# A graph-attention layer on one core: the first group's support moved between the two passes, mask sums in four column groups, another plan of row pieces, a wider spacing of each group's closing steps

## Chip, core and metric

The kernel runs on one core of a Trainium2 chip. The metric is device time in microseconds (us), the time of one launch on that core. Three runs of the kernel before gave 1388.2, 1388.37 and 1390.24 us, median 1388.37.

## The reference, cut to what matters

N = 4096 nodes with 128 features each, three attention heads, a dense 4096 x 4096 f32 matrix `adj` with few nonzeros (its diagonal `d` is used apart, and taken out of the matrix in the products). All is f32.

```
A = adj with its diagonal set to 0
support = A @ x                              # one product with the whole matrix
edge = GRU(support, x)
for each head k:
    hW = x @ W[k];  hp = (A>0) @ hW;  hm = (A<0) @ hW
    e_plus, e_minus = leaky_relu([hp,hm] @ a[k]), leaky_relu([hm,hp] @ a[k])
    att = softmax over each row of (e_plus[j] where A>0, e_minus[j] where A<0)
    sum += (att * A) @ hW
node = GRU(sum / 3, x)
out = layernorm(x + d * edge + d * node)
```

## The kernel before, in words

The matrix is read three times: as 128 column chunks of 512 KB in pass one, as row pieces for the softmax statistics, and as the same 128 chunks again in pass two. Nodes are taken in 8 **groups** of 512 columns (`W`); a chunk is two tiles of 128 rows by 512 columns, so a group has 16 chunks (`PAIRS`). Chunks go through a ring of six buffers (`RING`).

The order of work is written out by hand. Every engine (SyncE, which issues all transfers; TensorE; VectorE; ScalarE; GpSimd) runs the same list of 438 **slots** in order and does in each what `slot_work` or its own loop names for it. Engines keep step only through semaphores, so an engine may run some slots ahead of another.

- **Pass one** (slots 0 to 127, one chunk each). ScalarE makes the sign of the chunk (`signs`, L478) into one of four mask buffers, VectorE the mask of negative entries (`lower_mask`, L788). TensorE adds the chunk into the group's support (`support`, L618: two f32 products of 128x128 by 128x512, which the profile counts as two instructions each), then sums both masks over the rows against 32 columns of split attention vectors (`mask_sums`, L628: four bf16 products, stationary 128x32, moving 128x512). The two masks use two different sets of 32 columns of the array; both tiles of a chunk use the same two sets. In group 0 `u_columns` (L636) makes those vectors, four times. GpSimd zeroes the diagonal blocks (L451). After a group, in the slots of the next one, `finish` turns the sums into logit parts (q = 3 to 9: L653, L487, L800, L659, L804), spreads them to all partitions through memory (SyncE, L339 and L342), and computes the edge GRU from the support (q = 4: L483; q = 7 and 9: six f32 products, L667 to L673; ScalarE L493 to L499; VectorE L817 to L828), whose result SyncE stores (L346). At the end VectorE sets a flag for whether the matrix has negative entries (L812); every engine branches on it at slot 138 (`BRANCH`).
- **Rows** (from slot 25). `EARLY` and `LATE` plan pieces (tile, first column, width) with a start slot and a pace; `plan_rows` gives each piece's three units (one per head) a slot. VectorE makes a mask of the holes of a piece (L844), then per unit the logits and their running extreme (`row_unit`, L859); ScalarE takes the exponentials two slots later (`row_exps`, L514, preceded in wide pieces by a one-column shift, L512). SyncE loads a piece up to six slots ahead, once VectorE has made the holes of the piece two before it (L333). `merge_sums` closes a group of rows, and SyncE spreads the result to all partitions (`neg_max_bc`, L389); before the first of these it waits until all edge results are stored (L385).
- **Between the passes** (slots 128 to 157) run the last group's `finish` and row units.
- **Pass two** (from slot 158, one step per tile, 32 steps per group). ScalarE makes three weight tiles (`step_weights`, L534), VectorE multiplies them with the chunk (`step_products`, L963), TensorE adds three products (`step`, L692). There are three sets of buffers (`SETS`), so an engine leads the next by at most three steps. Row units go on along with steps 0 to 210.
- **Tail of a group**, in the steps of the next group: VectorE scales the sums (step 2, L986), TensorE mixes the heads (3, L716, and L700 to L702), ScalarE copies (5, L561), TensorE makes the gates (6, L722 to L724), ScalarE r, z, n (8, 9, 12), VectorE L995 to L1003 (10, 13), TensorE turns the result (15, L707), VectorE normalises (17 and 21), GpSimd takes the root (L456), SyncE stores (22). The steps are literal numbers in each engine's `tail`.

Of the kernel before, what the change touches and what calls it, by code (L numbers as in the profile page):

```python
# [13 lines left out]
P = 128  # L14
# [6 lines left out]
SLOTS, BLOCK, BLOCKS = 3, 1024, 6  # L21
# [19 lines left out]
PRE = 30  # L41
# [4 lines left out]

EARLY = (
    (25, 1.6, [(t, 0, 512) for t in range(6)]),  # L50
    (42, 0.88, [(t, 0, 1024) for t in range(6, 11)]),
    (58, 0.88, [(t, 512, 1024) for t in range(6)]),
    (74, 0.88, [(t, 1024, 1024) for t in range(6, 11)]),
    (90, 0.88, [(t, 1536, 1024) for t in range(6)]),
    (106, 0.85, [(t, 0, 2048) for t in range(11, 15)]),
    (128, 0.5, [(t, 0, 2048) for t in range(15, 18)]),
    (139, 2 / 3, [(t, 2560, 1536) for t in range(4)]),
    (152, 2 / 3, [(4, 2560, 1536), (5, 2560, 1536)]),
)
LATE = ([(t, 2048, 2048) for t in range(6, 18)]  # L60
        + [(t, c, 2048) for t in range(18, TILES) for c in (0, 2048)])
LATE_RATE = 0.885
# [3 lines left out]
def plan_rows():  # L66
    pieces, slot_of = [], []
    for start, rate, group in EARLY + ((FIRST, LATE_RATE, LATE),):
        at = 0.0
        for tile, c0, width in group:  # L70
            pieces.append((tile, c0, width))
            for _ in range(HEADS):
                slot_of.append(start + int(at))
                at += rate * width / 1024
    return pieces, slot_of
# [41 lines left out]
ROW_LOAD = [-1, -1] + [max(UNIT_SLOT[(p - 2) * HEADS] + 1, UNIT_SLOT[p * HEADS] - 6) for p in range(2, len(ROWS))]  # L117
# [3 lines left out]
LAST, EARLIER = GROUPS - 1, 8  # L121

# [9 lines left out]
def gnn_kernel(nc, x, x_t, adj, adj_t, w, w_t, a_t, edge_wih, edge_whh, node_wih, node_whh,  # L132
# [11 lines left out]
    with whole:  # L144
# [26 lines left out]
        half_logits = logits[:, :].rearrange("p (s j) -> p s j", s=SLOTS)  # L171
# [19 lines left out]
        with ExitStack() as one:  # L191
# [10 lines left out]
            row_pick_sb = sb1("row_pick_sb", [2 * UCOLS, CROWS])  # L202
            pm_sb = sb1("pm_sb", [2 * UCOLS, 2, W])
# [25 lines left out]
        scratch, eminus = heads[:, 0, :], heads[:, 1, :]  # L229
# [5 lines left out]
        u_input, eye_loaded, setup_loaded = sem("u_input"), sem("eye_loaded"), sem("setup_loaded")  # L235
        x_loaded, xt_loaded = [sem(f"x_loaded{i}") for i in range(STARTS)], [sem(f"xt_loaded{i}") for i in range(STARTS)]
# [38 lines left out]
        def chunk_place(n):  # L275

            return divmod(n % A_SLOTS, PAIRS)
# [5 lines left out]
        def wait_chunk(eng, n):  # L283
            g, q = chunk_place(n)
            if holds_diagonal(n):
                eng.wait_ge(chunk_clean, 2 * GROUPS * (n // A_SLOTS) + 2 * g + q % 2 + 1)
# [3 lines left out]
        def finish_at(slot):  # L290

            if slot < PAIRS:
                return None, None
            if slot < A_SLOTS:
                return slot // PAIRS - 1, slot % PAIRS
            if slot < A_SLOTS + PAIRS - 1:
                return GROUPS - 1, slot - A_SLOTS + 1
            return None, None

# [13 lines left out]
        with nc.Block() as block:  # L313
# [10 lines left out]
            def _(sp):  # L324
# [11 lines left out]
                def finish(g, q):  # L336
# [3 lines left out]
                    if q == 7:  # L340
                        sp.wait_ge(e_stored, 16 * (g + 1))
                        sp.dma_start(neg_e_bc[:, :, columns(g)], neg_e_dram[0:HEADS, columns(g)].partition_broadcast(P))\  # L342
                          .then_inc(bc_loaded[g], 16)
                    if q == 14:
                        sp.wait_ge(edge_made, g + 1)
# [15 lines left out]
                def slot_work(slot, negative):  # L361
                    if 1 <= slot <= A_SLOTS:
                        sp.wait_ge(chunk_done, slot)
                        load_chunk(slot + RING - 1)
                    fg, fq = finish_at(slot)
                    if fg is not None:
                        finish(fg, fq)
                    g, s = step_at(slot)
                    if g is not None and slot > FIRST and s % 2 == 0:
                        n = A_SLOTS + (slot - FIRST) // 2 - 1 + RING  # L370
                        if n < 2 * A_SLOTS:
# [31 lines left out]
                    if tg is not None and ts == 22:  # L403
# [6 lines left out]
                for i in range(STARTS):  # L410
                    n, t = N // STARTS, TILES // STARTS
                    sp.dma_start(x_sb[:, i * t:(i + 1) * t, :], x_tiles[:, i * t:(i + 1) * t, :]).then_inc(x_loaded[i], 16)
# [719 lines left out]
```

## Time and profile before

| | |
|---|---|
| median of three runs | 1388.37 us |
| profiled execution, its own time | 1389.27 us |
| its span, first to last instruction | 1387.5 us |
| mean granted TensorE clock, share of full speed | 0.950 |
| TensorE, VectorE, ScalarE busy | 1186.2, 1135.5, 1080.1 us |
| moved by the transfers | 235 MB |

Times in the trace count from the first instruction. Busy time is the union of an engine's instructions; a busy TensorE may still run two products at once in different columns of its array. "L692" is line 692 of the kernel before.

### The profile page before, as it was taken

The page shows a single profiled execution, that of the slowest core. Times are in us where ns is not written, and L with a number is a line of the kernel's source. Part 1 is how long each engine was busy: PE and PEld are TensorE (multiplying, and loading weights), DVE is VectorE, ACT ScalarE, POOL GpSimd, SP SyncE. Part 2 cuts the span into 40 slices and gives each one's busy share as a digit, 9 for nine tenths or more (in the row PEclk, how much of TensorE's full clock was granted, in tenths as well). Part 3 has the DMA queues.
Part 4 walks back from the last instruction along what each step waited for, and adds up shares of the span by engine and source line. Part 5 has one row for each costly group of instructions (what it writes and reads, how often), then busy time and mean ns, then how long its engine had stood idle before and what let it go on. Part 6 is the DMA issues. An engine that isn't in the chain of part 4 may idle for free.

```text
span 1387.5 us, 10708 instructions
## 1 busy us (share of the span) xinstructions
PE 1186.2 (85%) x3144; PEld 482.2 (35%) x3144; DVE 1135.5 (82%) x1355; ACT 1080.1 (78%) x1623; POOL 81.6 (6%) x77
## 2 busy tenths in 40 slices
PE   6899999999970378888898798889788887889996
PEld 3333333333320133334333233333333333344443
DVE  1126767877888999999999999998999899897673
ACT  2347678878977899988988889887897889886760
POOL 0000000000010000100010000001000030020010
PEclk8899999999985699999999999999999999999999
DMA  9567778887873335344353344334343444324310
GB/s 283 177 204 248 263 245 283 268 267 271 274 255 124 127 147 189 122 172 150 129 194 106 131 173 159 126 140 167 127 148 141 152 141 154 115 84 147 110 54 8
DMA packets 73761, 235.01 MB, mean 169 GB/s; under 512 B 12208, under 2 KB 21808, under 8 KB 67680
## 3 DMA queue, kind: packets, MB, share of 16 engines
q1 hardware_dynamic: 73696, 234.28, 48.5%
q8 instruction: 24, 0.39, 0.1%
q14 instruction: 41, 0.34, 0.1%
HBM read 229.86 MB, written 4.39 MB: 169 GB/s over the span
## 4 chain that ended last, share of the span: by engine, by line
PE 41%; ACT 25%; DVE 18%; issue 13%; DMA 1%; SPq 0%; DVEq 0%; POOLq 0%; POOL 0%; ACTq 0%
PE ps_all L618 17%; ACT weights L534 16%; PE ps_all L692 12%; ACT logits L514 8%; DVE products L963 8%; DVE logits L859 6%; PE ps_all L628 5%; PE ps_all L643 2%; PE ps_all L716 1%; DVE holes L844 1%; PE ps_all L645 1%; PE ps_all L702 1%; DVE heads L986 1%; ACT shift L512 1%; PE ps_all L659 0%
## 5 line engine op out<-in xcount | busy, mean ns | idle before, releaser
L692 PE MATMUL ps_all<-products,x_sb 128*128 128x512 f32 x1536 | 712.2, 616 | 164.8 <-DVE products L963 164.0
L534 ACT ACTIVATE weights<-neg_max_bc,e_col 128x512 f32<-128x512 f32 x768 | 485.9, 708 | 18.2 <-DVE products L963 16.2
L963 DVE TENSOR_TENSOR products<-weights,chunks 128x1536 f32<-128x1536 f32 x256 | 446.6, 1765 | 63.7 <-ACT weights L534 41.4
L692 PEld LDWEIGHTS ps_all<-products,x_sb 128*128 128x128 f32 x1536 | 290.6, 195 | 576.9 <-issue 384.6
L514 ACT ACTIVATE logits<-logits,shift 128x2048 f32<-128x2048 f32 (+1 forms) x159 | 310.8, 1954 | 5.2
L859 DVE CUSTOM_DVE_ANT_0 logits<-holes,neg_e_bc,neg_max 128x2048 f32<-128x2048 bf16 (+2 forms) x147 | 280.3, 1915 | 10.7 <-issue 9.1
L618 PE MATMUL ps_all<-chunks,x_sb 128*128 128x512 f32 x512 | 259.9, 631 | 5.3 <-DMA row_pick_sb<-in_row_pick 5.3
L859 DVE CUSTOM_DVE_ANT_0 logits<-holes,neg_e_bc 128x2048 f32<-128x2048 bf16 (+2 forms) x96 | 174.6, 1824 | 14.7 <-DMA neg_e_bc<-neg_e 13.6
L478 ACT ACTIVATE masks<-chunks 128x1024 bf16<-128x1024 f32 x128 | 129.8, 1044 | 59.8 <-PE ps_all L628 31.4
L618 PEld LDWEIGHTS ps_all<-chunks,x_sb 128*128 128x128 f32 x512 | 90.5, 195 | 126.7 <-issue 126.5
L788 DVE TENSOR_SCALAR masks<-masks 128x1024 bf16<-128x1024 bf16 x128 | 54.5, 432 | 76.1 <-ACT masks L478 76.0
L451 POOL TENSOR_TENSOR chunks<-chunks,keep_sb 128x128 f32<-128x128 f32 x64 | 62.0, 991 | 723.9 <-DMA chunks<-in_adj_t 723.9
L514 ACT ACTIVATE logits<-logits,row_shift 128x1024 f32<-128x1024 f32 (+1 forms) x84 | 87.7, 1045 | 20.6 <-DVE row_shift L835 20.5
L628 PE MATMUL ps_all<-masks,u_all 128*32 128x512 bf16 x512 | 80.4, 395 | 7.6 <-DVE masks L788 7.6
L844 DVE TENSOR_SCALAR holes<-row_sb 128x2048 bf16<-128x2048 f32 (+3 forms) x81 | 81.1, 1001 | 1.2
L512 ACT ACTIVATE shift<-neg_max 128x1 f32<-128x1 f32 x159 | 30.8, 194 | 58.9 <-DVE neg_max L859 58.5
L456 POOL TENSOR_TENSOR rstd<-var_eps,minus_half 128x4 f32<-128x4 f32 x8 | 19.3, 2418 | 577.6 <-DVE var_eps L1021 577.6
L628 PEld LDWEIGHTS ps_all<-masks,u_all 128*32 128x32 bf16 x512 | 14.8, 95 | 103.5 <-issue 73.5
L561 ACT ACTIVATE mix<-ps_all 128x512 f32<-128x512 f32 x8 | 4.8, 597 | 53.9 <-PE ps_all L716 53.9
L514 ACT ACTIVATION_READ_ACCUMULATOR logits<-logits,shift 128x1 f32 x159 | 29.6, 186 | 0.0
L775 DVE COPY u_rest<-ps_all 128x48 f32<-128x48 f32 x4 | 0.8, 208 | 33.6 <-PE ps_all L636 33.6
L643 PE MATMUL ps_all<-st_sb,wg 128*128 128x512 f32 x48 | 27.2, 650 | 0.0
(95 smaller groups left out, 456.9 us busy)
## 6 DMA issues: line engine op xcount, KB each, us to landing
chunks<-in_adj_t SPq DMA_DIRECT2D x256, 512.0 KB, 3.4
row_sb<-in_adj SPq DMA_DIRECT2D x47, 1024.0 KB, 5.6
row_sb<-in_adj SPq DMA_DIRECT2D x22, 512.0 KB, 4.8
neg_e_bc<-neg_e SPq DMA_DIRECT2D x8, 768.0 KB, 8.1
neg_max_bc<-stats SPq DMA_DIRECT2D x8, 768.0 KB, 4.7
scale_bc<-stats SPq DMA_DIRECT2D x8, 768.0 KB, 4.9
row_sb<-in_adj SPq DMA_DIRECT2D x6, 768.0 KB, 4.4
x_sb<-in_x SPq DMA_DIRECT2D x4, 512.0 KB, 8.5
```

What stands on the lines that cost most here:

```text
L451: ins = nc.gpsimd.tensor_tensor(own, own, keep_sb[:, :], ALU.mult)
L478: nc.scalar.activation(masks[:, n % MASKS, 0, :, :], chunks[:, n % RING, :, :], ACT.Sign).then_inc(signs_ready, 1)
L514: nc.scalar.activation(slot, slot, ACT.Sigmoid, bias=own, scale=-1.0, accum_out=expsum[:, PLACE[p], tile, k:k + 1]).then_inc(logits_used, 1)
L534: return nc.scalar.activation(weight, neg_max_bc[:, g % 2, k, :], ACT.Sigmoid, bias=e_col[:, column:column + 1])
L618: nc.tensor.matmul(ps_s[g % 2], x_sb[:, t, :], chunks[:, n % RING, j, :], start=(t == 0), stop=(t == TILES - 1))
L628: last = nc.tensor.matmul(ps_pm[g % 2][m * UCOLS:(m + 1) * UCOLS, :], u_all[:, t, :], masks[:, n % MASKS, m, j, :], start=(t == 0), stop=( ...
L643: last = nc.tensor.matmul(dst, wg[:, i, first * H:(first + 1) * H], moving, start=True, stop=rest is None)
L692: last = nc.tensor.matmul(ps_u[g % 2][k], x_sb[:, s, :], products[:, c % SETS, k, :], start=(s == 0), stop=(s == TILES - 1))
L788: nc.vector.tensor_scalar(masks[:, n % MASKS, 1, :, :], masks[:, n % MASKS, 0, :, :], 0.0, None, ALU.is_lt)\
L844: nc.vector.tensor_scalar(holes[:, 0:width], row_sb[:, p % 2, 0:width], 0.0, MASKED, ALU.is_le, ALU.mult)\
L859: nc.vector.tensor_tensor_reduce(out=logits[:, LOGIT_AT[u] * BLOCK:LOGIT_AT[u] * BLOCK + width], in0=holes[:, 0:width], in1=neg_e_bc[:, k, ...
L963: nc.vector.tensor_tensor(own, weights[:, c % SETS, :, :], slot.unsqueeze(1).broadcast_to([P, HEADS, W]), ALU.mult)\
```

## The change

The support of group 0 is no longer summed in pass one: its 16 chunks are loaded a second time after pass one (`again_at`, two chunks in each of slots 129 to 136), so there are 272 chunk loads in place of 256, and group 0's edge GRU moves from the slots of group 1 to slots 137 to 147 (`edge`, split off from `finish`). `x`, the gate weights and the diagonal are loaded later. The four mask products of a chunk go to four sets of 32 columns; the copy and the small product that adds them up (L653) are 128 rows deep in place of 64. `finish` runs two slots earlier. Rows have another plan (84 pieces in place of 81), with pacing by column and a term per piece. Pass two begins at slot 154. A group's tail steps move from (2, 3, 5, 6, 8, 9, 10, 12, 13, 15, 17, 21, 22) to (2, 3, 9, 10, 16, 17, 18, 22, 23, 25, 28, 31, 31), but for the last group.

Counted from the two plans, rows go so (columns count each head):

| | slots 0 to 127 | up to pass two | pass two |
|---|---|---|---|
| before | 96 units, 101376 columns, 32 pieces, 17.3 MB | 27 units, 46080 columns, 9 pieces | 120 units, 245760 columns, 40 pieces |
| after | 91 units, 115712 columns, 31 pieces, 20.4 MB | 26 units, 34816 columns, 8 pieces | 135 units, 242688 columns, 45 pieces |

```diff
-PRE = 30
+PRE = 26
 FIRST = A_SLOTS + PRE
...
+AGAIN = A_SLOTS + 1
+COLUMN_CHUNKS = A_SLOTS + PAIRS
...
 EARLY = (
...
+    (25, 1400, [(t, 0, 512) for t in range(6, 16)]),
+    (41, 1400, [(t, 0, 1024) for t in range(16, 22)]),
+    (57, 1400, [(t, 0, 1536) for t in range(4)]),
+    (73, 1400, [(t, 0, 2048) for t in range(22, 25)]),
+    (89, 1400, [(t, 512, 2048) for t in range(6, 9)]),
+    (105, 1400, [(t, 512, 2048) for t in range(9, 12)]),
+    (121, 1400, [(0, 1536, 2048)]),
+    (127, 2600, [(t, 1536, 2048) for t in range(1, 4)]),
+    (138, 2600, [(t, 3584, 512) for t in range(4)]),
+    (142, 1800, [(4, 0, 2048), (5, 0, 2048)]),
 )
...
+LATE_RATE = 1410
...
+            for k in range(HEADS):
+                at += (width / 2 + 120) / rate if k == 0 else 0
                 slot_of.append(start + int(at))
-                at += rate * width / 1024
+                at += (width + 64) / rate
...
+TAIL = dict(zip(TAIL_STEPS, (2, 3, 9, 10, 16, 17, 18, 22, 23, 25, 28, 31, 31)))
+LAST_TAIL = dict(zip(TAIL_STEPS, (2, 3, 5, 6, 8, 9, 10, 12, 13, 15, 17, 21, 22)))
...
         def finish_at(slot):
+            if PAIRS <= slot < A_SLOTS + PAIRS - 2:
+                return slot // PAIRS - 1, slot % PAIRS + 2
             return None, None
+
+        def edge_at(slot):
+            g, q = finish_at(slot)
+            last = slot - (AGAIN + PAIRS // 2) + 4
+            return ([(g, q)] if g else []) + ([(0, last)] if 4 <= last <= 14 else [])
...
+        def again_at(slot):
+            i = 2 * (slot - AGAIN)
+            return (i, i + 1) if 0 <= i < PAIRS else ()
...
+                    for i in again_at(slot - 1):
+                        sp.wait_ge(support_done, i + 1)
+                        load_chunk(A_SLOTS + i + RING)
...
                 for g in range(GROUPS + 1):
-                    first = A_SLOTS + g * PAIRS + 2 * g
-                    if 0 < g and 4 * g > 18:
-                        root(g - 1)
                     if g < GROUPS:
-                        clean(first)
-                        clean(first + 1)
-                    if 0 < g and 4 * g <= 18:
+                        clean(COLUMN_CHUNKS + g * PAIRS + 2 * g)
+                        clean(COLUMN_CHUNKS + g * PAIRS + 2 * g + 1)
+                    if g > 0:
                         root(g - 1)
...
                     for j in range(2):
-                        t = 2 * q + j
                         for m in range(2):
-                            last = nc.tensor.matmul(ps_pm[g % 2][m * UCOLS:(m + 1) * UCOLS, :], u_all[:, t, :], masks[:, n % MASKS, m, j, :],
-                                                    start=(t == 0), stop=(t == TILES - 1), skip_group_check=True)
+                            first = (2 * j + m) * UCOLS
+                            last = nc.tensor.matmul(ps_pm[g % 2][first:first + UCOLS, :], u_all[:, 2 * q + j, :], masks[:, n % MASKS, m, j, :],
+                                                    start=(q == 0), stop=(q == PAIRS - 1), skip_group_check=True)
...
                 for slot in range(ALL_SLOTS):
+                    if PAIRS <= slot < A_SLOTS:
+                        support(slot)
                     if slot < A_SLOTS:
-                        support(slot)
                         mask_sums(slot)
-                    if slot == first_step(GROUPS) - EARLIER + 2:
+                    for i in again_at(slot):
+                        support(A_SLOTS + i)
+                    if slot == first_step(GROUPS) - EARLIER + 5:
                         last_early()
```

## Rows read from the trace of the kernel before

**Rows 1.** Busy time by stage: stretch, length, each engine's busy us (instructions), clock, DMA.

```profile
0.00:74.10 74.10, 57.69 (x199) 24.81 (x199) 14.15 (x55) 21.56 (x21) 3.96 (x13) 0.86 0.71 229
74.10:398.50 324.40, 324.35 (x1050) 111.92 (x1050) 225.42 (x437) 242.28 (x350) 19.33 (x28) 1.00 0.77 261
398.50:468.85 70.35, 11.03 (x24) 5.18 (x24) 62.69 (x79) 52.84 (x85) 0.00 (x0) 0.58 0.47 158
468.85:1238.00 769.15, 655.12 (x1518) 276.86 (x1518) 736.52 (x684) 676.11 (x1030) 47.44 (x28) 0.97 0.39 143
1238.00:1387.50 149.50, 138.02 (x354) 63.40 (x354) 96.73 (x103) 87.31 (x140) 10.85 (x9) 0.98 0.24 83
```

**Rows 2.** TensorE timeline in pass one: start us, us, what, count.

```profile
119.82 0.61 PE L628 MATMUL ps_all<-masks,u_all 128*32 128x512 bf16 x4
120.36 1.98 PE L618 MATMUL ps_all<-chunks,x_sb 128*128 128x512 f32 x4
122.27 0.61 PE L628 MATMUL ps_all<-masks,u_all 128*32 128x512 bf16 x4
```

**Rows 3.** L628 alone in one slot: stretch, length, PE, PEld, clock, DMA share, GB/s.

```profile
205.12:205.14 0.02, 0.01 (x2) 0.01 (x2) 1.00 1.59 614
...
205.35:205.37 0.02, 0.02 (x4) 0.00 (x0) 1.00 0.00 0
```

**Rows 4.** Group 0, TensorE timeline: a support product, the last mask sum.

```profile
49.62 3.78 PE L618 MATMUL ps_all<-chunks,x_sb 128*128 128x512 f32 x4
...
73.48 0.61 PE L628 MATMUL ps_all<-masks,u_all 128*32 128x512 bf16 x4
```

**Rows 5.** Busy time by stretch, as in rows 1: the first 25 us, the last group.

```profile
0.00:25.00 25.00, 14.27 (x43) 6.91 (x44) 4.90 (x22) 5.71 (x6) 2.04 (x9) 0.86 0.93 311
351.50:397.80 46.30, 46.30 (x151) 16.00 (x150) 36.26 (x49) 36.58 (x48) 6.34 (x8) 1.00 0.81 280
```

**Rows 6.** TensorE timeline: an edge GRU's first four products, and what follows them.

```profile
188.25 1.13 PE L643 MATMUL ps_all<-st_sb,wg 128*128 128x512 f32 x2
...
191.79 1.88 PE L618 MATMUL ps_all<-chunks,x_sb 128*128 128x512 f32 x4
```

**Rows 7.** Timeline between the passes: start us, us, what [idle before, releaser].

```profile
397.84 0.61 PE L628 MATMUL ps_all<-masks,u_all 128*32 128x512 bf16 x4
...
419.24 0.14 DVE L812 TENSOR_SCALAR negative_int<-ps_all 1x1 int32<-1x1 f32 x1
...
423.31 0.75 DVE L817 SCALAR_TENSOR_TENSOR g_arg<-ps_all,bias,g_r 128x512 f32<-128x512 f32 x1 [3.93 <-issue]
...
468.85 1.76 DVE L963 TENSOR_TENSOR products<-weights,chunks 128x1536 f32<-128x1536 f32 x1 [2.53 <-ACT weights L534]
```

**Rows 8.** Groups by shape, VectorE and ScalarE: count, busy us, mean ns, idle before.

```profile
L859 DVE CUSTOM_DVE_ANT_0 logits<-holes,neg_e_bc,neg_max 128x2048 f32<-128x2048 bf16 x78 | 183.6, 2353 | 1.2 <-issue 0.3
L859 DVE CUSTOM_DVE_ANT_0 logits<-holes,neg_e_bc,neg_max 128x1536 f32<-128x1536 bf16 x18 | 31.9, 1815 | 0.2
...
L844 DVE TENSOR_SCALAR holes<-row_sb 128x2048 bf16<-128x2048 f32 x47 | 57.8, 1229 | 0.2
L859 DVE CUSTOM_DVE_ANT_0 logits<-holes,neg_e_bc 128x512 f32<-128x512 bf16 x18 | 12.1, 685 | 8.0 <-DMA neg_e_bc<-neg_e 7.8
L514 ACT ACTIVATE logits<-logits,shift 128x2048 f32<-128x2048 f32 x141 | 282.4, 2003 | 4.6
```

**Rows 9.** Transfers by line: queue, count, KB each, median us from issue to landing.

```profile
neg_max_bc<-stats SPq DMA_DIRECT2D x8, 768.0 KB, 4.7
...
edge_out<-g_edge SPq DMA_DIRECT2D x8, 256.0 KB, 4.5
```

**Rows 10.** Waits from 468.9 to 1238 us: who for whom, total us, times, longest.

```profile
DVE products L963 <- ACT weights L534: 30.5, 22, 3.5
...
ACT mix L561 <- PE ps_all L716: 26.1, 6, 5.3
```

**Rows 11.** VectorE timeline in pass two, in the tail of the fifth group.

```profile
1080.87 1.76 DVE L963 TENSOR_TENSOR products<-weights,chunks 128x1536 f32<-128x1536 f32 x1 [3.52 <-ACT weights L534]
```

More of the change, by code:

```diff
@@ L116, with tail_plan @@
 MERGE = [UNIT_SLOT[u] + LAG for u in LAST_UNIT]
-ROW_LOAD = [-1, -1] + [max(UNIT_SLOT[(p - 2) * HEADS] + 1, UNIT_SLOT[p * HEADS] - 6) for p in range(2, len(ROWS))]
+ROW_LOAD = [15, 16] + [max(UNIT_SLOT[(p - 2) * HEADS] + 1, UNIT_SLOT[p * HEADS] - 6) for p in range(2, len(ROWS))]
 LAST, EARLIER = GROUPS - 1, 8
+TAIL_STEPS = ("scale", "sum", "mix", "gates", "r", "z", "arg", "n", "node", "turn", "norm", "rest", "store")
+TAIL = dict(zip(TAIL_STEPS, (2, 3, 9, 10, 16, 17, 18, 22, 23, 25, 28, 31, 31)))
+LAST_TAIL = dict(zip(TAIL_STEPS, (2, 3, 5, 6, 8, 9, 10, 12, 13, 15, 17, 21, 22)))
+def tail_plan(g):
+    return LAST_TAIL if g == LAST else TAIL
 def first_step(g):
@@ L226, in gnn_kernel @@
             rstd = sb2("rstd", [P, GTILES])
-        scratch, eminus = heads[:, 0, :], heads[:, 1, :]
+        half_logits = logits[:, 0:SLOTS * ROWHALF].rearrange("p (s j) -> p s j", s=SLOTS)
+        scratch, eminus = (logits[:, (SLOTS * ROWHALF + i * PART):(SLOTS * ROWHALF + (i + 1) * PART)] for i in range(2))
         row_whole = row_sb[:, :, :].rearrange("p s j -> p (s j)")
@@ L402, in slot_work @@
                     tg, ts = tail_at(slot)
-                    if tg is not None and ts == 22:
+                    if tg is not None and ts == tail_plan(tg)["store"]:
                         sp.wait_ge(normed, tg + 1)
@@ L457, in root @@
                       .then_inc(rstd_ready, 1)
-                for n in range(A_SLOTS):
+                for n in range(COLUMN_CHUNKS):
                     if holds_diagonal(n):
@@ L578, in slot_work @@
                         finish(fg, fq)
+                    for eg, eq in edge_at(slot):
+                        edge(eg, eq)
                     g, s = step_at(slot)
@@ L617, in support @@
                         t = 2 * q + j
-                        nc.tensor.matmul(ps_s[g % 2], x_sb[:, t, :], chunks[:, n % RING, j, :], start=(t == 0), stop=(t == TILES - 1))
+                        ins = nc.tensor.matmul(ps_s[g % 2], x_sb[:, t, :], chunks[:, n % RING, j, :], start=(t == 0), stop=(t == TILES - 1))
+                    if n >= A_SLOTS:
+                        ins.then_inc(support_done, 1)
                 def mask_sums(n):
@@ L719, in tail @@
                             state_gates(g, gates)
-                    if s == 6:
+                    if s == at["gates"]:
                         pe.wait_ge(mix_copied, g + 1)
@@ L754, in _ @@
                         finish(fg, fq)
+                    for eg, eq in edge_at(slot):
+                        edge(eg, eq)
                     g, s = step_at(slot)
@@ L1040, in slot_work @@
                         finish(fg, fq)
+                    for eg, eq in edge_at(slot):
+                        edge(eg, eq)
                     g, s = step_at(slot)
```

180 lines of the change are left out of this document (93 added, 87 removed).

## The prediction, as written before the result was known

> **What bounds the kernel now.** I read the busy time by stage first, cut at the slots' own borders [rows 1]. In the first 74 us no engine is full and the granted clock is 0.86: TensorE starts and stops. From 74.1 to 398.5 us TensorE is busy without a gap at full clock, VectorE for 225 and ScalarE for 242 of 324 us: this stage goes at TensorE's pace. From 398.5 to 468.85 TensorE is nearly idle and VectorE carries the time. From 468.85 to 1238 VectorE is busy 736.5 of 769 us, with 32.6 us idle in all. The end is TensorE's again, 138 of 149.5 us.
>
> Second, TensorE's timeline in pass one gives the pitch [rows 2]: one slot is 122.27 - 119.82 = 2.45 us, of which the support takes 122.27 - 120.36 = 1.91 and the mask sums 0.54. Third, the mask sums alone [rows 3]: two products start together and the other two 0.23 us later. So two sets of columns already work at once; the second pair waits for the first.
>
> Fourth, the start [rows 4, 5]: group 0 ends with the mask sum of slot 15, at 74.1, and the transfers are at 0.93 of their time, 311 GB/s, in the first 25 us. Fifth, the waits of pass two [rows 10, 11]: VectorE's only wait worth a name is for ScalarE's weights, 30.5 us in 22 pieces; ScalarE itself waits 26.1 us for the mixed heads, in six tails. The longest pieces, as [rows 11], lie in the tails, about three to a tail.
>
> The sum is made against the profiled execution, 1389.27 us (span 1387.5), 0.9 us over the median; I do not correct for that. A measurement of this kernel can tell about 0.2%, near 3 us, from no change.
>
> **Part by part.**
>
> *Group 0 without its support.* It loses 16 times 1.91 = 30.6 us of TensorE, so 74.1 becomes 43.5 if all else stands. What is late next is the transfers: 16 chunks (8.4 MB), 2.1 MB of transposed x, about half of x and some small things, 11.8 MB at 311 GB/s [rows 5], 38 us. ScalarE, busy 21.6 us there [rows 1], hides behind that. Bounds 38 and 50 (the same bytes at 240 GB/s); I take 43, near what subtraction gives: **-31.1**. Against it: TensorE now does little in group 0, so group 1 begins at low clock. A slot's support at the half clock is 3.78 against 1.98 us [rows 2, 4]; one such slot: **+2**.
>
> *Mask sums in four column sets.* If all four start together the second pair's 0.23 us goes, in 112 slots of groups 1 to 7: **-25.8** (in group 0 they are covered by the transfers). The trace has two sets at once, never four; the bounds are therefore 0.23 saved and, were the four to go one by one, 0.23 each, 4 x 0.23 less the 0.23 forecast = 0.69 us a slot more than forecast. I take the first, since two sets cost each other nothing in [rows 3]. The copy and the small product behind them become deeper (128 rows for 64), not longer in columns, and columns are what the prices in [rows 8] grow with: zero.
>
> *Edge GRU of group 0 out of pass one.* Four of its six products take 191.79 - 188.25 = 3.5 us [rows 6], so six 5.3: **-5.3** here.
>
> *Denser rows in pass one.* 14336 more columns, on ScalarE at 2.003 us for 2048 [rows 8] 14 us, and some 6 for the extra shifts of wide pieces: 242 becomes 262 us, of now 298. VectorE: 16.5 us at 2.353 for 2048: 242 of 298. Both stay covered by TensorE, but with less slack (ScalarE 88% in place of 75%), and the masks reach TensorE through both. Bounds 0 and 20; I take **+3**. So pass one should end at 398.5 - 31.1 + 2 - 25.8 - 5.3 + 3 = 341.3.
>
> *Between the passes.* Before, from the last mask sum (398.5) to the flag it is 20.9 us, then 3.9 of branch, and 45.6 to the first product at 468.85 [rows 7]. Now TensorE has, ahead of the flag, 14 of the 16 supports (26.7 us), two small products (2) and the last group's gates (5.3): the flag comes at 35, and VectorE, which has only pieces 30 to 32 left to do before it, waits for it, some 15 us. Queued behind that branch on every engine are all later row units. Behind the flag, rows shrink: before, 18 units of 1536 columns (1.815) and six holes (0.95 each, an estimate by width), 38.4 us; now 12 of 512 (0.685), 6 of 2048 (2.353) and their holes, 26.9 [rows 8]: -11.5. Group 0's GRU adds five VectorE instructions of at most 0.75 [rows 7]: +3.75. The last stored edge result now comes late (slot 147), and the weights of pass two wait for its store and the spread behind it, 4.5 + 4.7 us [rows 9], and 2 of weights; the last piece's hole mask and three units cover 8.3 of these, and the 2.53 us that the first product waited before go into it: +0.4. The narrow pieces each wait for a load that begins only with the holes of the piece two before: +2. So 35 + 49.5 - 11.5 + 3.75 + 0.4 + 2 = 79.15 us in place of 70.35: **+8.8**. Bounds -5 (the supports run ahead and the flag is early) and +18 (chunk loads are late). The second loading, 16 chunks on SyncE's queue, costs SyncE waits for `support_done`; behind them stand the row pieces of slots 132 to 148, in the +2.
>
> *Rows in pass two.* 87 units of 2048, 30 of 1536, 18 of 1024 (between the rows' prices, about 1.25) in place of 120 of 2048: 281.5 against 282.4 us of VectorE; holes 49 either way. **0**, bounds -3 and +6 (15 more units, each with its own overheads on both engines).
>
> *Tail steps apart.* ScalarE then meets the mixed heads six steps after TensorE's step, more than the three that it can lead, so its wait goes, and with it the lateness that VectorE sees. Of VectorE's 30.5 us in waits about 26 are in tails (groups 0 to 5); I leave one short wait to each tail: **-22**, bounds 0 and -30. GpSimd's root now always stands behind the cleaning of the group's two diagonal chunks, loaded by step 20 at the latest, and the root is wanted from step 28: nothing.
>
> *The end.* From 1238 on the same products and the last group's unchanged tail: 0.
>
> Sum: -31.1 + 2 - 25.8 - 5.3 + 3 + 8.8 - 22 = -70.4, so **1318.9**, taken as 1319.
>
> **The rivals.**
>
> *A. The pairs stay.* The four products still go two and two: 25.8 us come back, **1345**. For it: no row has four at once. Against: the two sets in [rows 3] run without hindering each other. The Trainium skill speaks against the change here: TensorE: Matmul & The Clock Gate, Part 2, Step-by-step, marks the fourth column quadrant of one bus table as having a hardware bug, 'not supported'; by it the fourth product would have to wait, as in this rival. No row shows that quadrant used by itself.
>
> *B. Transfers set pass one's pace.* In 74.1 to 398.5 us 84.7 MB were moved (261 GB/s); now 88.9 MB in 298 us, 298 GB/s. The best whole group reached 280 [rows 5], with TensorE as its bound, and the first 25 us 311. At 280 the stage takes 317.5 us: 19 more, **1338**. It decides if chunks come later than TensorE frees them.
>
> *C. The tail's wait moves.* Another engine in the chain (the turn, the root, the next group's first sum) makes VectorE wait as long: the 22 us come back, **1341**. For it: VectorE is 96% busy and close to ScalarE (676 of 769 us), so any wait shows. Against: each step now has two or more steps between giver and taker, except r, z and n, which had that before as well.
>
> *D. The four go one by one* (the other side). If a switch among four column sets lets none overlap, the mask sums cost 0.92 us in place of the 0.23 forecast for the starts, 0.69 x 112 = 77 us: **1396**, slower than before by 7 us. It decides at about 0.62 us a slot over the forecast. Against it stands that two overlap now.
>
> **How the numbers follow.** Forecast 0.62, A 0.10, B 0.12, C 0.12, D 0.04. The likeliest is 1319. With every term at its better bound but not all together it may reach about 1300 (group 0 at 38, -5; between the passes without its +8.8; tails -8 more); A, B and C lie at 1338 to 1345, with 7 us for a late flag above: the range is 1300 to 1352, which leaves out D and the pairs of A, B and C together. Faster by over 0.2%: all but D, less a little for two rivals at once and a bad middle, 0.95; within 0.2% 0.01; slower 0.04.
>
> **What would show it.** In the changed profile: the last mask sum of slot 15 near 43 us; mask sums taking 0.3 in place of 0.54 of a slot, all four starting together, and a slot of 2.22 us; pass one over near 341; TensorE busy for 35 us after it, VectorE idle some 15 us before the flag; the first product near 420; ScalarE's wait for the mixed heads gone in seven tails and VectorE's wait for weights down to under 10 us. I am wrong if the slot stays at 2.45 (A), if masks wait for chunk transfers in groups 4 to 7 (B), if VectorE's idle time in pass two stays near 30 us under another name (C), or if the stretch between the passes is not longer than 70 us.

## The result and the profile after

The changed kernel takes **1334.79 us** (median of four runs, 1333.04 to 1335.91), the kernel before 1389.06 beside it: ratio 0.961, 95% interval 0.959 to 0.962. That is 54 us less; the forecast was 70 less, 1319 us.

First the busy time by stage of the changed kernel, columns as in [rows 1]: group 0, the rest of pass one, between the passes, the stretch in which VectorE is full, the end.

```profile
0.00:40.93 40.93, 23.62 (x135) 17.21 (x135) 12.63 (x52) 18.97 (x19) 2.03 (x9) 1.00 0.90 321
40.93:350.07 309.14, 300.43 (x1043) 109.68 (x1039) 232.98 (x401) 254.57 (x365) 24.01 (x32) 0.99 0.86 292
350.07:426.70 76.63, 41.05 (x104) 17.50 (x100) 58.90 (x88) 51.99 (x95) 1.74 (x4) 0.80 0.67 235
426.70:1180.89 754.19, 648.64 (x1494) 271.76 (x1494) 734.55 (x710) 676.17 (x1070) 48.79 (x29) 0.98 0.40 145
1180.89:1333.60 152.71, 141.61 (x378) 66.89 (x378) 99.08 (x117) 88.01 (x139) 9.71 (x7) 0.97 0.24 81
```

Against [rows 1], group 0 lost 33.2 us, the rest of pass one 15.3, VectorE's stretch 15.0; between the passes 6.3 came on and in the end 3.2, where 24 more of TensorE's instructions now lie (378 for 354, a group's turn moved there by the wider steps). Group 0 ends at 40.93 where 43 was forecast, and pass one at 350.07 where 341.3 was forecast: all that is missing in pass one lies after group 0. There TensorE is idle for 309.14 - 300.43 = 8.7 us, where in [rows 1] it was hardly ever idle (0.05 us).

The slot's pitch, on TensorE's timeline (start, us, instruction, [idle before, releaser]):

```profile
40.38 0.62 PE L675 MATMUL ps_all<-masks,u_all 128*32 128x512 bf16 x4 [1.24 <-DVE masks L844]
40.93 3.47 PE L660 MATMUL ps_all<-chunks,x_sb 128*128 128x512 f32 x4
...
49.66 0.40 PE L675 MATMUL ps_all<-masks,u_all 128*32 128x512 bf16 x4
49.99 1.98 PE L660 MATMUL ps_all<-chunks,x_sb 128*128 128x512 f32 x4
51.91 0.40 PE L675 MATMUL ps_all<-masks,u_all 128*32 128x512 bf16 x4
...
72.31 0.62 PE L675 MATMUL ps_all<-masks,u_all 128*32 128x512 bf16 x4 [3.65 <-DVE masks L844]
```

A slot is 51.91 - 49.66 = 2.25 us, against 2.45 in [rows 2]; the mask sums take 49.99 - 49.66 = 0.33 of it, against 0.54. The last row stands behind the longest gap of TensorE after group 0.

The clock column of the stage rows cannot be read in group 0: this trace's first clock record lies at 43.95 us, and the 1.00 before it stands for no record. The mask sums at 40.38 take 0.62 us, as they do at 72.31, where the granted clock is 0.50, and not the 0.40 of 49.66. So TensorE works at the lower of its two levels at the end of group 0 and into group 1's first support (3.47 us for 1.98).

Whether four sets of columns work at once is seen in slices of 20 ns, mask sums alone (stretch, length, TensorE, weight loads, clock, busy share of the transfers, GB/s):

```profile
49.64:49.66 0.02, 0.00 (x0) 0.00 (x0) 1.00 1.33 512
49.66:49.68 0.02, 0.02 (x4) 0.02 (x4) 1.00 0.56 205
```

In one slice none runs and in the next all four, so the four start within 20 ns of each other, in place of the two and two of [rows 3].

Groups 2 and 7 of pass one, by stage as above:

```profile
86.40:129.30 42.90, 42.90 (x154) 15.80 (x150) 34.80 (x87) 38.17 (x73) 2.43 (x4) 1.00 0.86 283
...
304.40:349.90 45.50, 43.25 (x154) 15.84 (x150) 37.06 (x49) 36.93 (x47) 6.50 (x8) 1.00 0.81 289
```

Group 2 goes at TensorE's pace. Group 7 is 2.6 us longer, and TensorE is idle for 2.25 of them, nearly all for masks that come late.

The gap at 68 us and the stretch between the passes, on the timelines of ScalarE, VectorE and TensorE:

```profile
70.60 0.69 DVE L918 CUSTOM_DVE_ANT_0 logits<-holes,neg_e_bc 128x512 f32<-128x512 bf16 x1 [7.47 <-DMA neg_e_bc<-neg_e]
...
71.78 1.06 ACT L513 ACTIVATE masks<-chunks 128x1024 bf16<-128x1024 f32 x1 [7.51 <-DMA chunks<-in_adj_t]
...
349.74 0.40 PE L675 MATMUL ps_all<-masks,u_all 128*32 128x512 bf16 x4
...
381.57 0.14 DVE L868 TENSOR_SCALAR negative_int<-ps_all 1x1 int32<-1x1 f32 x1 [7.13 <-PE ps_all L710]
...
387.44 0.43 DVE L903 TENSOR_SCALAR holes<-row_sb 128x512 bf16<-128x512 f32 x1 [3.13 <-issue]
...
426.70 1.76 DVE L1022 TENSOR_TENSOR products<-weights,chunks 128x1536 f32<-128x1536 f32 x1 [4.34 <-ACT weights L575]
```

At 70 us both engines that make masks wait for transfers, VectorE for the spread of group 0's logits, ScalarE for a chunk. Between the passes the flag comes 381.57 - 350.07 = 31.5 us after the last mask sum (35 forecast) and VectorE waits 7.13 us for it (15 forecast). The 3.13 us at 387.44 follow the flag, as the 3.93 did in [rows 7]: the branch. The first product waits 4.34 us for its weights. The stretch of [rows 7], 70.35 us, is now 76.63 (79.15 forecast).

Waits from 426.6 to 1181 us (who for whom, total us, times, longest):

```profile
DVE products L1022 <- ACT weights L575: 14.9, 10, 4.3
...
DVE products L1022 <- PE ps_all L743: 4.4, 4, 1.4
```

Against [rows 10], VectorE's wait for weights fell from 30.5 to 14.9 us (4.3 of it before the first product; under 10 was forecast), and ScalarE's wait for the mixed heads, 26.1 us, is gone from the stretch. New is VectorE's wait for TensorE, 4.4 us.

### The profile page after: what moved, and what is told of

It is laid out like the page before. It is cut to its first block, busy times and chain, and to the rows that moved or that the text cites. A ratio compares the mean times of both kernels' runs of the same rounds, so it can differ in the third digit from the quotient of the medians.

```text
span 1333.6 us, 10825 instructions
## 1 busy us (share of the span) xinstructions
PE 1155.3 (87%) x3144; PEld 483.0 (36%) x3144; DVE 1138.1 (85%) x1364; ACT 1089.7 (82%) x1686; POOL 86.3 (6%) x81
## 4 chain that ended last, share of the span: by engine, by line
PE 34%; ACT 31%; DVE 17%; issue 14%; DMA 3%; SPq 1%; DVEq 0%; POOL 0%; POOLq 0%; ACTq 0%
ACT weights L575 18%; PE ps_all L660 13%; PE ps_all L743 12%; ACT logits L555 11%; DVE products L1022 6%; DVE logits L918 5%; PE ps_all L675 2%; PE ps_all L690 2%; DVE holes L903 2%; DMA chunks<-in_adj_t 1%; PE ps_all L692 1%; ACT shift L553 1%; DVE heads L1045 1%; DMA neg_e_bc<-neg_e 1%; PE ps_all L767 1%
## 5 line engine op out<-in xcount | busy, mean ns | idle before, releaser
L555 ACT ACTIVATE logits<-logits,shift 128x2048 f32<-128x2048 f32 (+3 forms) x204 | 359.9, 1764 | 6.6
L918 DVE CUSTOM_DVE_ANT_0 logits<-holes,neg_e_bc,neg_max 128x2048 f32<-128x2048 bf16 (+3 forms) x156 | 311.9, 2007 | 1.8
L660 PE MATMUL ps_all<-chunks,x_sb 128*128 128x512 f32 x512 | 253.3, 621 | 0.0
L918 DVE CUSTOM_DVE_ANT_0 logits<-holes,neg_e_bc 128x2048 f32<-128x2048 bf16 (+3 forms) x96 | 145.8, 1531 | 8.5 <-DMA neg_e_bc<-neg_e 7.5
L553 ACT ACTIVATE shift<-neg_max 128x1 f32<-128x1 f32 x204 | 39.4, 193 | 87.4 <-DVE neg_max L918 86.8
L675 PE MATMUL ps_all<-masks,u_all 128*32 128x512 bf16 x512 | 53.3, 422 | 19.1 <-DVE masks L844 18.8
L555 ACT ACTIVATE logits<-logits,row_shift 128x512 f32<-128x512 f32 (+1 forms) x48 | 41.6, 868 | 3.6 <-DVE row_shift L894 3.6
L555 ACT ACTIVATION_READ_ACCUMULATOR logits<-logits,shift 128x1 f32 x204 | 38.1, 187 | 0.0
L767 PE MATMUL ps_all<-heads,w_sb 128*128 128x512 f32 x48 | 22.4, 604 | 0.8 <-DVE heads L1049 0.8
```

Of the source, the lines that this page charges most:

```text
L553: nc.scalar.activation(own, neg_max[:, PLACE[p], tile, k:k + 1], ACT.Copy, bias=-SHIFT).then_inc(shift_made, 1)
L555: nc.scalar.activation(slot, slot, ACT.Sigmoid, bias=own, scale=-1.0, accum_out=expsum[:, PLACE[p], tile, k:k + 1]).then_inc(logits_used, 1)
L660: ins = nc.tensor.matmul(ps_s[g % 2], x_sb[:, t, :], chunks[:, n % RING, j, :], start=(t == 0), stop=(t == TILES - 1))
L675: last = nc.tensor.matmul(ps_pm[g % 2][first:first + UCOLS, :], u_all[:, 2 * q + j, :], masks[:, n % MASKS, m, j, :], start=(q == 0), stop ...
L918: nc.vector.tensor_tensor_reduce(out=logits[:, LOGIT_AT[u] * BLOCK:LOGIT_AT[u] * BLOCK + width], in0=holes[:, 0:width], in1=neg_e_bc[:, k, ...
```

## The experiments

Times are medians; ratios are to the kernel before on the same chip, with 95% intervals. The kernels e7, e8 and e9 start from the kernel before, all others from the changed one. Code is cut to what matters; "..." marks a cut. "First product to the end" is the time from VectorE's first product of pass two to the last instruction, from one profiled execution: 918.65 us before, 906.9 after.

### The four column sets: taken back, and alone

Taken back in the changed kernel (e2):

```
-                            first = (2 * j + m) * UCOLS
+                            first = m * UCOLS
...
-                                                    start=(q == 0), stop=(q == PAIRS - 1), skip_group_check=True)
+                                                    start=(q == j == 0), stop=(q == PAIRS - 1 and j == 1), skip_group_check=True)
...
```

> The changed kernel with the mask sums of both tiles in the same two column sets again (two and two, as before). If TensorE sets the pace of all of pass one: a slot 0.21 us longer, 112 slots, 24 us: 1358 to 1360. If ScalarE and VectorE, which are late with masks at some slots of groups 4 to 7 in the changed trace, cover a part: 1345 to 1353. Rival: the four sets give nothing outside the trace's modelled ends: 1335.

1350.32 us, 0.973 (0.970 to 0.976): 15.5 us more than with four sets, within the middle expectation. The mask sums alone in slices of e2, columns as in the slices above:

```profile
202.70:202.74 0.04, 0.02 (x2) 0.02 (x4) 1.00 2.24 922
202.74:202.90 0.16, 0.16 (x2) 0.09 (x4) 1.00 1.00 410
202.90:203.00 0.10, 0.10 (x4) 0.00 (x0) 1.00 0.66 246
```

Two products run, and only in the last slice do the other two join. The kernel before with the four sets alone (e7):

```
-                            last = nc.tensor.matmul(ps_pm[g % 2][m * UCOLS:(m + 1) * UCOLS, :], u_all[:, t, :], masks[:, n % MASKS, m, j, :],
-                                                    start=(t == 0), stop=(t == TILES - 1), skip_group_check=True)
+                            first = (2 * j + m) * UCOLS
+                            last = nc.tensor.matmul(ps_pm[g % 2][first:first + UCOLS, :], u_all[:, t, :], masks[:, n % MASKS, m, j, :],
+                                                    start=(q == 0), stop=(q == PAIRS - 1), skip_group_check=True)
...
```

> The kernel before with the four column sets for the mask sums alone. Theory: with the lighter row plan nothing else is late, so all 128 slots are 0.21 us shorter: 25 to 27 us, 1361 to 1364. Rival: as in the changed kernel, where taking them back cost 15.5 us: 1371 to 1375.

1367.14 us, 0.985 (0.983 to 0.986): 21 us gained, less than the theory gave and more than the rival. The profiled pass one ends at 375.84, 22.7 us earlier than before. In the changed kernel pass one gains less from the same step: it ends at 363.65 in e2, 13.6 us after the change. In e2 TensorE is idle for 2.9 us of it after group 0, with four sets for 8.7.

### The tail's steps: taken back, and alone

```
-TAIL = dict(zip(TAIL_STEPS, (2, 3, 9, 10, 16, 17, 18, 22, 23, 25, 28, 31, 31)))
+TAIL = dict(zip(TAIL_STEPS, (2, 3, 5, 6, 8, 9, 10, 12, 13, 15, 17, 21, 22)))
```

> The changed kernel with the tail steps of the kernel before (2, 3, 5, 6, 8, ...), everything else as changed. Changed kernel: 1334.8 us. My forecast's step: the wider steps are worth 22 us, so 1357. Reading of the changed trace: VectorE's waits for weights in the stretch from the first product on fell from 30.5 to about 11 us, but the turn of the sixth group's tail (2.7 us of TensorE) now falls into the end where TensorE is the bound, so they are worth 12 to 16 us: 1347 to 1351. Rival: the wait has only moved, so under 5 us: below 1340.

1354.84 us, 0.977 (0.975 to 0.979): 20 us more, near the forecast's 22 and over the 12 to 16 read from the changed trace. Its waits from 425.6 to 1198 us show the two waits of [rows 10] again:

```profile
DVE products L1022 <- ACT weights L575: 31.2, 20, 4.5
ACT mix L602 <- PE ps_all L767: 17.2, 4, 4.7
```

The kernel before with the wider steps alone (e8):

```
+TAIL = dict(zip(TAIL_STEPS, (2, 3, 9, 10, 16, 17, 18, 22, 23, 25, 28, 31, 31)))
-                    if s == 5:
+                    if s == at["mix"]:
...
-                    if s == 15:
+                    if s == at["turn"]:
...
```

> The kernel before with the wider tail steps alone. Forecast's step: VectorE's waits in the tails go, 22 us less 2.7 for the turn that moves into the end: 1367 to 1371. Undoing the steps in the changed kernel cost 20 us. Rival: with the old row plan the ScalarE time per step is less, the waits were fewer to begin with, and the gain is about 12 us: 1375 to 1378.

1361.10 us, 0.980 (0.978 to 0.983): 27 us gained, more than the expectation's upper end. First product to the end is 891.45 us, less than the 906.9 of the whole change, which has the same tail steps. So something else in the change makes pass two longer.

### Both of these, without the moved support (e9)

```
 # kernel before, with both edits:
+                            first = (2 * j + m) * UCOLS
...
+TAIL = dict(zip(TAIL_STEPS, (2, 3, 9, 10, 16, 17, 18, 22, 23, 25, 28, 31, 31)))
...
```

> The kernel before with the four column sets and the wider tail steps; the support of the first group stays in pass one and the rows keep their plan. Theory (the two parts add up): 1388 - 21 - 27 = 1340 us, range 1337 to 1343, pass one over at 376, first product near 446, 892 us from there to the end. Beside the changed kernel with the row plan of before (1332.8) the moved support is then worth some 7 us. Rival (the moved support carries the gain that its first 33 us promise): 1350 or more. Rival (the moved support is given back in full between the passes): 1333 or less.

1343.2 us, 0.966 (0.964 to 0.967). The kernel before took 1390.39 beside it, so 47 us less, and 21 + 27 are 48: the two parts add up. Its stages, as above:

```profile
0.00:70.20 70.20, 53.51 (x194) 24.66 (x194) 14.14 (x55) 21.56 (x21) 3.60 (x13) 0.88 0.72 239
70.20:376.14 305.94, 302.68 (x1055) 111.09 (x1054) 224.45 (x436) 239.85 (x348) 20.14 (x29) 0.99 0.81 276
376.14:448.42 72.28, 10.90 (x28) 4.85 (x24) 64.34 (x80) 53.99 (x85) 0.00 (x0) 0.57 0.46 157
448.42:1341.30 892.88, 782.91 (x1872) 339.74 (x1872) 831.01 (x786) 763.76 (x1170) 51.37 (x36) 0.98 0.38 137
```

### The row plan taken back (e5)

The changed kernel, with pieces and pacing of before, and pass two at slot 158 again:

```
-PRE = 26
+PRE = 30
-    (25, 1400, [(t, 0, 512) for t in range(6, 16)]),
+    (25, 1.6, [(t, 0, 512) for t in range(6)]),
...
-LATE_RATE = 1410
+LATE_RATE = 0.885
```

> The changed kernel with the row plan of the kernel before (81 pieces, slot plan and pace of before, pass two at slot 158), all else as changed. Theory: the new plan's 15 more units in pass two cost about 8 us there, which is what is missing of the tails' gain: from the first product to the end 899 us in place of 907; pass one loses its late masks (pass one over 2 to 4 us earlier); the stretch between the passes has 11.5 us more row work: 84 to 88 us in place of 76.6. In all 1330 to 1337. Rival: the missing 8 us have another cause, and the stretch from the first product stays at 905 to 908 us: 1337 to 1345.

1332.78 us, 0.960 (0.957 to 0.962): no difference from the whole change that the times can tell, and within the theory's 1330 to 1337. But the stretch between the passes is longer, and the one behind it shorter, than the theory had them (84 to 88 and 899 us). Two large amounts cancel:

```profile
0.00:39.90 39.90, 23.17 (x134) 17.20 (x134) 12.63 (x52) 18.59 (x19) 2.03 (x9) 1.00 0.91 323
39.90:348.56 308.66, 301.79 (x1042) 109.95 (x1042) 221.37 (x433) 241.09 (x347) 23.31 (x32) 0.98 0.85 286
348.56:438.86 90.30, 41.16 (x104) 17.50 (x100) 69.70 (x85) 56.52 (x89) 3.37 (x4) 0.76 0.64 219
438.86:1331.10 892.24, 784.47 (x1872) 339.51 (x1872) 831.01 (x786) 763.85 (x1171) 52.70 (x36) 0.98 0.38 137
```

With the new plan the stretch between the passes is 76.63 in place of 90.30, 13.7 us less, and first product to the end 906.93 in place of 892.24, 14.7 us more. VectorE is busy 831.01 us there, and in the changed kernel, cut the same way:

```profile
426.57:1333.50 906.93, 790.25 (x1872) 338.65 (x1872) 833.63 (x825) 764.30 (x1209) 58.51 (x36) 0.97 0.37 134
```

Only 2.6 of the 14.7 us are VectorE's work; ScalarE's is the same to 0.5. The other 12 are time in which VectorE waits, most of it for weights (changed kernel, then e5):

```profile
DVE products L1022 <- ACT weights L575: 15.6, 11, 4.3
DVE products L1016 <- ACT weights L569: 5.1, 6, 2.5
```

Without the wait of the first product, which lies ahead of this stretch (4.3 and 2.5), it is 11.3 against 2.6 us. That the old row plan gives this shorter stretch does not hang on one execution: with the wide tail steps and the old rows, e8, e9, e5 and e10 (below) take 891.45, 892.88, 892.24 and 893.1 us. Beside e9, e5 also gives the price of the moved support: pass one 27.6 us shorter (376.14 to 348.56), between the passes 18.0 longer.

### Pieces or spacing (e11, e12)

The new plan has other pieces in pass two, and its pacing holds a gap ahead of a piece's first unit and then runs the units closer. In the changed kernel one of the late waits looks so (timeline):

```profile
588.46 2.01 ACT L555 ACTIVATE logits<-logits,shift 128x2048 f32<-128x2048 f32 x1
...
592.30 0.67 ACT L608 ACTIVATE t_z<-ps_all,rz_bias 128x512 f32<-128x512 f32 x1
...
593.10 2.00 ACT L555 ACTIVATE logits<-logits,shift 128x2048 f32<-128x2048 f32 x1
...
595.10 5.60 ACT L575 ACTIVATE weights<-neg_max_bc,e_col 128x512 f32<-128x512 f32 x9
...
597.16 1.76 DVE L1022 TENSOR_TENSOR products<-weights,chunks 128x1536 f32<-128x1536 f32 x1 [2.54 <-ACT weights L575]
```

Two exponentials of 2 us and two tail steps (r at 587.67, not shown, and z at 592.30) fall into two steps of ScalarE, and the product after them is 2.54 us late. Two kernels cross the halves, both with the late diagonal of the next section (e3 with the new rows, e10 with the old). Among these kernels the new plan costs 903.9 - 893.1 = 10.8 us from the first product to the end. e11 has the new pieces evenly spaced in pass two:

```
-                at += (width / 2 + 120) / rate if k == 0 else 0
+                late = start == FIRST
+                at += (width / 2 + 120) / rate if k == 0 and not late else 0
                 slot_of.append(start + int(at))
-                at += (width + 64) / rate
+                at += ((width / 2 + 120) / HEADS + width + 64) / rate if late else (width + 64) / rate
```

> The changed kernel with the late diagonal (1331.2) and the new pieces, but in pass two the three units of a piece stand evenly apart (one or two steps from one to the next) where the change puts a gap of two or three steps ahead of a piece's first unit and then runs the units closer. Theory 'the uneven spacing makes ScalarE late': the 14 us that pass two loses against the old row plan mostly go: first product to the end 893 to 897 in place of 904, VectorE's waits for weights in pass two from 15 down to 5, so 1320 to 1324. Rival 'the pieces themselves' (15 more units, three widths, more instructions for the same columns): no change, 1329 to 1333.

1326.26 us, 0.955 (0.953 to 0.956), between the two expectations; first product to the end 901.4, where the same kernel with the uneven spacing (e3 below) has 903.9: near the rival's "no change", and far from the theory's 893 to 897. Its waits from 423.5 to 1167.9 us:

```profile
DVE products L1024 <- PE ps_all L745: 9.3, 6, 3.7
DVE products L1024 <- ACT weights L577: 5.6, 5, 4.3
```

The wait for weights fell to 5.6 us as expected (15.0 in e3), but the wait for TensorE rose to 9.3 (2.8 in e3): the time moved more than it went. e12 has the old pieces with the change's spacing (against e10):

```
-            for _ in range(HEADS):
+            for k in range(HEADS):
+                late = start == FIRST
+                at += (width / 2 + 120) / 1410 if k == 0 and late else 0
                 slot_of.append(start + int(at))
-                at += rate * width / 1024
+                at += (width + 64) / 1410 if late else rate * width / 1024
```

> The other half of the pair: the kernel with the old pieces and the late diagonal (1327.6), but in pass two with the uneven spacing of the change. Theory 'spacing': first product to the end goes up from 893 by some 10, VectorE's waits for weights from 5 to 13 or more, so 1336 to 1340. Rival 'the pieces themselves': stays at 893, 1326 to 1330.

1345.9 us, 0.969 (0.968 to 0.971), 6 us over the range of "spacing": first product to the end 909.9 in place of the 893.1 of e10, its partner with even spacing. Its waits from 434 to 1190 us:

```profile
DVE products L1019 <- ACT weights L572: 20.0, 17, 2.9
```

Its partner e10 waits 4.5 us in the same steps (434.2 to 1175 us). So the spacing costs the old pieces 17 us, most of it as this wait, and the new pieces 2.5 us. With even spacing the new pieces cost 8 (901.4 against 893.1). Either half alone costs time, and the two do not add: together they cost 10.8, and with the change's spacing the new pieces are the better ones (903.9 against 909.9). Why the new pieces cost 8 us with even spacing stays open; VectorE's wait there is for TensorE (9.3 us, 3.2 in e10), and no run takes that apart.

### The diagonal out of the way of the chunks (e3, e10)

```
+                    if slot == A_SLOTS + 20:
                         with nc.allow_non_contiguous_dma(reason="4096 diagonal elements"):
                             sp.dma_start(d_sb[:, :], diagonal).then_inc(d_loaded, 16)
```

> The changed kernel with the load of the 4096 diagonal elements moved from slot 18 to slot 148. Theory: the diagonal's small packets hold the transfers back near 55 us, so that a chunk comes late, TensorE stands for 3.65 us at 68.5 and then works at half clock for a few slots; without it pass one ends 4 to 6.5 us earlier: 1328.5 to 1331. Rival: the backlog is that of x, gate weights, row pieces and chunks together, and the gap stays: within 2 us of 1335.

1331.15 us, 0.960 (0.958 to 0.962): 3.6 us less by the medians, but 1 us by the ratios, whose interval lies over that of the change, 0.959 to 0.962. The times alone do not tell the two apart; the profile does. The gap at 68 us, on TensorE's timeline:

```profile
68.97 0.40 PE L676 MATMUL ps_all<-masks,u_all 128*32 128x512 bf16 x4 [0.87 <-DVE masks L845]
```

3.65 became 0.87 us, and pass one ends at 345.31. The same with the row plan of before (e10, slot 152):

```
+                    if slot == A_SLOTS + 24:
...
```

> The changed kernel with the row plan of before and the diagonal loaded at slot 152 in place of 18. Theory (the two edits meet different stretches, the diagonal at 60 to 72 us, the rows behind it): pass one over near 344, 3 to 4 us below the 1332.8 of the row plan alone, so 1329. Rival (with the old rows ScalarE and VectorE have slack in pass one and the late chunk is caught up): no change, 1332 to 1334.

1327.64 us, 0.955 (0.953 to 0.956), 5 us under e5, and here the intervals do not touch: this pair shows that the diagonal's place costs time. e10 and e11 are the best of all kernels here, 7 to 9 us under the changed one; they do not differ by more than a measurement can tell.

### Two tries at an earlier flag, both missed (e4, e6)

Both add to e3. e4 puts the closing products ahead of the supports of the same slot:

```
-                    for i in again_at(slot):
-                        support(A_SLOTS + i)
                     if slot == first_step(GROUPS) - EARLIER + 5:
                         last_early()
...
                         edge(eg, eq)
+                    for i in again_at(slot):
+                        support(A_SLOTS + i)
```

> As e3_late_diagonal, and in slots 129 to 136 TensorE takes the last group's closing products ahead of the two supports of the slot. Theory: VectorE waits 7.1 us for the flag, behind 14 supports; with 12 ahead of it the flag comes 3.8 us earlier and all behind the branch with it: 3.5 to 4 us under e3. Rival: the stretch between the passes is set by the rows' loads or by group 0's edge result, whose supports end no earlier: within 1 us of e3.

1336.83 us, 0.964 (0.962 to 0.966), 5.7 slower than e3. TensorE's and VectorE's timelines:

```profile
351.41 1.73 PE L700 MATMUL ps_all<-pm_sb,row_pick_sb 128*7 128x512 f32 x2 [4.80 <-DVE pm_sb L851]
...
379.68 0.15 DVE L869 TENSOR_SCALAR negative_int<-ps_all 1x1 int32<-1x1 f32 x1 [8.79 <-PE ps_all L711]
```

The first closing product waits 4.80 us for VectorE's copy, with every support queued behind it, and the flag comes 33.1 us after the last mask sum, later than the 31.5 of the change. e6 sums one support a slot, then three, with group 0's GRU two slots later:

```
...
-            last = slot - (AGAIN + PAIRS // 2) + 4
+            last = slot - (AGAIN + 10) + 4
...
-            i = 2 * (slot - AGAIN)
-            return (i, i + 1) if 0 <= i < PAIRS else ()
+            i = slot - AGAIN
+            return (i,) if 0 <= i < 7 else range(3 * i - 14, 3 * i - 11) if 7 <= i < 10 else ()
```

> As e3_late_diagonal, but group 0's 16 supports one a slot in slots 129 to 135 (7), then three a slot in 136 to 138, and its edge GRU two slots later. Theory: the flag, 31.5 us behind the last mask sum, comes at about 22, VectorE's 7.1 us of waiting for it are gone, and TensorE does the other nine supports under VectorE's row units: 6 to 7 us under e3, 1324 to 1325.5. Rival: group 0's edge result, the spread behind it and the first weights end no earlier, since the same TensorE work lies ahead of them: within 2 us of e3.

1339.73 us, 0.964 (0.963 to 0.966), 8.6 slower than e3. Waits from 346.5 to 432.9 us:

```profile
ACT st_sb L529 <- PE ps_all L661: 13.0, 1, 13.0
DVE holes L904 <- DMA row_sb<-in_adj: 11.1, 2, 10.9
```

The flag comes 2.1 us earlier, but the later supports keep SyncE waiting to load chunks, and behind those waits stand the row loads: VectorE waits 10.9 us for one. Neither order was cheaper than the change's; no other was tried.

## Why the prediction was right, and where it was off

The parts that e7, e9 and e5 separate, from the spans of their profiled executions, beside the prediction's terms put together the same way (support: -31.1 + 2 - 5.3, and the +8.8 without the rows' -11.5 + 2; rows: -11.5 + 2 + 3 + 0). Each span is one execution, and the executions of one kernel lie 1 us (e8) to 6 us (e5) apart:

| step | span | measured | forecast |
|---|---|---|---|
| before | 1387.5 | | |
| + four sets (e7) | 1364.5 | -23.0 | -25.8 |
| + tail steps (e9) | 1341.4 | -23.1 | -22 |
| + support moved, loads later (e5) | 1331.3 | -10.1 | -16.1 |
| + row plan (the change) | 1333.6 | +2.3 | -6.5 |
| sum | | -53.9 | -70.4 |

**Group 0 and its support.** Right for group 0: -33.2 against -31.1. Part of it is the mask sums', which the prediction took as covered in group 0: in e9, with the support still there, group 0 already ends at 70.20. Between the passes the moved support cost 18.0 us (e5 beside e9), forecast 18.3. The -5.3 of the edge GRU came as forecast: a GRU's 12 of TensorE's instructions are gone from the stretch (72 for 84). Off were the "+2" and "+3" for clock and masks, 5 us, for which 8.7 us of idle time and some 4 of half clock were measured: 1.5 in the support at 40.93, and 2.7 in the two slots from 72.31 on, behind the gap of 3.65 us, of which 0.87 is left without the diagonal (e3).

**Mask sums.** Right in kind, a little large: a slot loses 0.20 us, not 0.23, in 112 slots 22.4 for 25.8. Rivals A and D are false: the four start together. The page of the Trainium skill called TensorE: Matmul & The Clock Gate, Part 2, Step-by-step, speaks of the fourth quadrant as 'not supported' in one table. This case's trace does not bear it out for this use: the fourth column set works beside the other three, with 0.33 us for all four. Read as rival A, that table of the Trainium skill would have given 1345 us; which use its mark is meant for, no run here shows.

**Between the passes.** +6.3 for +8.8. The flag was earlier and VectorE's wait shorter than forecast; the final wait for weights was 4.34 against 2.53 before. The rows' own part was larger than forecast, -13.7 (e5) for -9.5.

**Rows in pass two: the step that failed.** The prediction set 0, bounds -3 and +6, because the columns, and so the busy time, stay the same. They nearly do: VectorE 831.0 and 833.6 us. But VectorE and ScalarE each follow a written order, at most three steps apart, and the time went into waits, 8.7 us of it VectorE's for weights: +14.7 us, outside the bounds. That close spacing of units on ScalarE makes such waits is shown with the old pieces (e12 beside e10, 17 us); with the new pieces it is 2.5 us (e3 beside e11), and the rest of their price is not explained. The +14.7 took the whole of the 13.7 us that the new plan gained between the passes; the row terms together are 8.8 of the 16.5 us by which the forecast gain was too large.

**Tails.** Right: -22 forecast, -23 to -27 with the old rows, -20 with the new. Rival C holds in a small part: after the change VectorE waits 4.4 us for TensorE, and 9.3 in e11. Rival B is false as a pace: group 2 goes at 42.90 us with TensorE never idle, at 283 GB/s; the whole stretch after group 0 moved 292 GB/s, over the 280 that the rival took as the limit; and ScalarE's last wait for a chunk in pass one ends at 73.06 us, so none falls into groups 4 to 7. It is true only around 68 us.

## What to carry to other kernels

A plan that moves the same work elsewhere must be priced by the order in which two nearly full engines meet it, not by busy time: compare the waits of the two orders, step by step. Test a change of several parts by taking each part back and by making each alone; here a part worth nothing in sum was +14 and -14 in two stages, and the two better kernels take it back (e10) or space it evenly (e11), both with the diagonal loaded late. When work is taken out of a stage, look at what stands in the load queue at that place: what the work had covered may now hold an engine up.

## What was not expected of the hardware

The diagonal is 16 KB, but 4096 elements that lie apart. Transfers of the changed kernel from 40 to 75 us (queue, count, KB each, median us to landing), then stretches as above, of the changed kernel and, the last two, of e3, which has no diagonal there:

```profile
d_sb<-in_adj SPq DMA_DIRECT2D x1, 16.0 KB, 8.4
```

```profile
45.00:50.00 5.00, 5.00 (x19) 1.36 (x17) 1.11 (x3) 2.58 (x4) 1.28 (x4) 1.00 1.04 399
...
55.00:60.00 5.00, 5.00 (x22) 2.05 (x21) 0.52 (x2) 0.06 (x2) 0.00 (x0) 1.00 0.93 183
...
70.00:75.00 5.00, 2.69 (x7) 1.22 (x8) 4.26 (x13) 2.54 (x3) 0.00 (x0) 0.63 1.02 402
...
55.00:60.00 5.00, 5.00 (x18) 1.83 (x19) 1.15 (x4) 2.11 (x2) 0.00 (x0) 1.00 0.77 312
60.00:65.00 5.00, 5.00 (x19) 1.83 (x18) 0.56 (x2) 1.06 (x1) 0.00 (x0) 1.00 0.83 154
```

It took as long to land as a chunk of 512 KB (8.8 us in the same view). From 55 to 60 us the transfers are at 0.93 of their time and move 183 GB/s; e3 moves 312 there. Not all of the slow time is the diagonal's: the changed kernel moves 230 and 233 GB/s from 60 to 70 us, and e3 too falls, to 154, from 60 to 65. In both the spread of group 0's logits is issued shortly before (61.29 and 58.90 us); that it is the cause is not shown. The changed kernel's row at 70 us also shows the clock: after TensorE's gap the granted clock of these 5 us is 0.63 on the mean, between the two levels of 1.2 and 2.4 GHz.
